# Rope attention as one unrolled pipeline with fp32r stacks in 64-row tiles

## The chip, the cores and the metric

The kernel runs on one core of a Trainium2 chip. The metric is device time in microseconds for one execution of the whole program, which is two transformer layers; the change touches one stage of the first layer. A run's time is the core's. The engines are called TensorE (PE, and PEld for its weight loads), VectorE (DVE), ScalarE (ACT), GpSimd (POOL) and SyncE (SP, which here only issues transfers).

## What is computed

The stage in question is causal attention with rotary positions over one sequence of 2048 tokens, model width 256, 16 heads of width 16:

```python
q = _apply_rope(jnp.einsum('bsd,hkd->bhsk', x, wq.reshape(H, dk, D)), sin, cos)
k = _apply_rope(jnp.einsum('bsd,hkd->bhsk', x, wk.reshape(H, dk, D)), sin, cos)
v = jnp.einsum('bsd,hkd->bhsk', x, wv.reshape(H, dk, D))
scores = jnp.einsum('bhqk,bhsk->bhqs', q, k) / jnp.sqrt(jnp.asarray(dk, x.dtype))
scores = jnp.where(causal, -jnp.inf, scores)
attn = jax.nn.softmax(scores, axis=-1)
out = jnp.einsum('bhqs,bhsv->bqhv', attn, v).reshape(B, S, H * dk)
```

Ahead of it stand the modulation and a normalisation; behind it a routed feed-forward layer, a second layer with decaying linear attention, and a ternary feed-forward layer.

## The kernel before

Tokens lie in 16 tiles of 128, and four tiles make a chunk of 512 (`GN`). The front, `rope_front`, makes q and k for one chunk in each turn, turns them to heads on partitions, and splits each number into three bf16 parts: ScalarE copies the high part (`high_part`), VectorE subtracts (`rests`), ScalarE copies the middle part (`middle_part`), GpSimd subtracts once more (`low_parts`), and SP stores the parts to DRAM (`store_parts`, `qk_parts`). The last chunk's parts are made in a block of their own.

`rope_attention` takes heads in groups of four. Each head has a query stack `qst` and a key stack `kst`: six parts of 16 rows, so that one bf16 matmul over 96 rows adds up the products that a float32 product needs. A load of one group is twelve transfers, six a side (`load_stacks`). Every score is computed twice. Once with queries on partitions, to find the row maximum: one matmul over 96 rows for 128 queries and up to 512 keys (`score_piece`, into one of three banks `PM`), a second matmul that adds the mask on the diagonal, and a reduction on VectorE (`reduce_piece`). The negated maximum of a query is then split into three bf16 parts (`maxima_parts`, on GpSimd), turned by TensorE into rows (`turn_maxima`), and copied by ScalarE into rows 96 to 127 of the query stack (`shift_rows`). The second time keys are on partitions: one matmul over all 128 rows gives score minus maximum (into one of three banks `ST`), and ScalarE takes the exponential of one bank, that is one head, 128 keys and up to 512 queries. GpSimd cuts the diagonal blocks (`affine_select`). The values are float32 matmuls with a stationary tile of 32 columns, one for each of the four heads side by side, which also add up the denominators (`values`, into `AV`). When a chunk's keys are through, ScalarE copies the sums, TensorE turns them, and VectorE normalises.

A step is one group and one chunk `cq` of queries. There are `GT * (cq + 1)` blocks of 128 keys in it, and pieces of 512 keys or, on the diagonal, of 128 to 512. The steps of two groups stand in one hardware loop of two turns (`nc.Fori(0, HGROUPS // 2)`), in this order:

```python
steps = [(0, 3), (1, 3), (0, 2), (0, 1), (1, 2), (0, 0), (1, 1), (1, 0)]
```

`attention_order()` is a planner in Python: it holds a clock for each engine and costs for each operation, and writes out the order in which all engines take maxima ("max"), row copies ("shift"), exponentials ("exp") and turned sums ("turn"). Each engine runs its own list in order, and semaphores tie them together. A turn of the loop ends with a barrier, and the first group of the next turn is loaded at the end of the turn.

Of the kernel before, what the change touches and what calls it, by code (L numbers as in the profile page):

```python
# [23 lines left out]
P = 128  # L24
S = 2048
# [14 lines left out]
Q_PART = (0, 0, 1, 1, 0, 2)  # L40
K_PART = (0, 1, 0, 1, 2, 0)
# [217 lines left out]
def rope_front(nc, bank, x, v_all, ident, eps, mods, parts_dram, ins):  # L259


    with ExitStack() as c:
# [10 lines left out]
        part = sb("part", [P, 4, 3, GN], BF16)  # L273
        rest = sb("rest", [P, 4, GN])
        sem = Stage(nc, c, "rf", *LN_SEMS, "load", "qk", "v", "turned", "vcopy", "high", "rest", "middle",
                    "parts", "store")
# [10 lines left out]
        with nc.Block() as block:  # L287
# [18 lines left out]
            @block.tensor  # L306
            def _(pe):
                norm.tensor(nc, pe, sem)
        sem.clear()
# [5 lines left out]
        def middle_part(a, j):  # L315
            a.wait_ge(sem["rest"], j + 1)
            nc.scalar.copy(part[:, j, 1, :], rest[:, j, :]).then_inc(sem["middle"], 1)

        def rests(v):
            for j in range(4):  # L320
                v.wait_ge(sem["high"], j + 1)
                nc.vector.tensor_tensor(rest[:, j, :], bank[4 + j][:], part[:, j, 0, :],
                                        ALU.subtract).then_inc(sem["rest"], 1)

        def low_parts(gp):
            for j in range(4):
                gp.wait_ge(sem["middle"], j + 1)
                nc.gpsimd.tensor_tensor(part[:, j, 2, :], rest[:, j, :], part[:, j, 1, :],
                                        ALU.subtract).then_inc(sem["parts"], 1)

        def store_parts(sp, g):
            for j in range(4):
# [3 lines left out]
                sp.dma_start(dst, part[:, j]).then_inc(sem["store"], 16)  # L336
            sp.wait_ge(sem["store"], 64)

        def all_parts(a):
            for j in range(5):  # L340
                if j < 4:
                    high_part(a, j)
                if j:
                    middle_part(a, j - 1)

        def turn(g, first=False, last=False):


            with nc.Block() as block:
                @block.vector  # L350
                def _(v):
                    chain = Chain(v, sem["vec"])
                    if not first:
                        rests(v)
# [17 lines left out]
                def _(a):  # L372
                    if not first:
                        all_parts(a)
# [10 lines left out]
                def _(pe):  # L385
# [6 lines left out]
                    for i in range(GT // 2):  # L392
# [13 lines left out]
                        if i == 0 and not first:  # L406
                            pe.wait_ge(sem["rest"], 4)
# [6 lines left out]
                if not first:  # L414
                    @block.gpsimd
                    def _(gp):
                        low_parts(gp)

# [9 lines left out]
        with nc.Block() as block:  # L428
            @block.vector
            def _(v):  # L430
                rests(v)

            @block.scalar
            def _(a):
                all_parts(a)

            @block.gpsimd
            def _(gp):
                low_parts(gp)
# [7 lines left out]
def attention_order():  # L447
# [7 lines left out]

    order = []


    steps = [(0, 3), (1, 3), (0, 2), (0, 1), (1, 2), (0, 0), (1, 1), (1, 0)]
    maxima = [(s, piece) for s, (_, cq) in enumerate(steps) for piece in pieces(cq)]  # L460
    exps = [(s, kb, h) for s, (_, cq) in enumerate(steps) for kb in range(GT * (cq + 1)) for h in range(HG)]
    pe = dve = act = 0.0
    reduced, exped = [], []
    parts, rows = {}, {}
    m = e = shifted = 0
    while e < len(exps):
        s, kb, h = exps[e]
        if shifted < len(steps) and shifted <= s + 1 and parts.get(shifted, 1e9) <= max(pe, act if shifted > s else 0):
            order.append(("shift", shifted))
            pe += 0.3  # L470
            act = max(act, pe) + 2.0
            rows[shifted] = act
            shifted += 1
            continue
        can_m = m < len(maxima) and maxima[m][0] <= s + 2
        can_e = s in rows and (rows[s] <= pe or not can_m)
        if not can_e and not can_m:
# [1413 lines left out]
```

## Time and profile before

| | |
|---|---|
| runs | 1721.62, 1727.81, 1729.54 us |
| median | 1727.81 us |
| profiled execution | 1722.7 us, its span from first to last instruction |
| TensorE busy | 1487.8 us, 86% |
| VectorE busy | 945.4 us, 55% |
| ScalarE busy | 794.6 us, 46% |
| GpSimd busy | 436.4 us, 25% |

The profile is that of one execution, and the rows below are from it. Busy time is time in which an engine had at least one instruction in it. Matmuls overlap in the array, so a TensorE that is shown busy need not be at its peak; where its rate matters, the distance between the starts of neighbouring instructions tells it. Percentages are averages over stages with different limits.

### The profile page before, as it was taken

The page shows a single profiled execution, that of the slowest core. Times are in us where ns is not written, and L with a number is a line of the kernel's source. Part 1 is how long each engine was busy: PE and PEld are TensorE (multiplying, and loading weights), DVE is VectorE, ACT ScalarE, POOL GpSimd, SP SyncE. Part 2 cuts the span into 40 slices and gives each one's busy share as a digit, 9 for nine tenths or more (in the row PEclk, how much of TensorE's full clock was granted, in tenths as well). Part 3 has the DMA queues.
Part 4 walks back from the last instruction along what each step waited for, and adds up shares of the span by engine and source line. Part 5 has one row for each costly group of instructions (what it writes and reads, how often), then busy time and mean ns, then how long its engine had stood idle before and what let it go on. Part 6 is the DMA issues. An engine that isn't in the chain of part 4 may idle for free. (4 is left out here: it accounts for less than half of the span.)

```text
span 1722.7 us, 24608 instructions
## 1 busy us (share of the span) xinstructions
PE 1487.8 (86%) x9108; PEld 1019.2 (59%) x9152; DVE 945.4 (55%) x1871; ACT 794.6 (46%) x1480; POOL 436.4 (25%) x424
## 2 busy tenths in 40 slices
PE   5827999985999997786699999999999999997597
PEld 2511333321233332553698989898988989887477
DVE  4857888622988651466444453535353535356654
ACT  1320677773277776232444444434353444442454
POOL 0240010111001111000343333425161525343233
PEclk8965899997699999898799999999999999998799
DMA  3267000028100006002000000000000000001100
GB/s 148 73 126 96 1 1 1 1 31 105 14 1 1 1 1 75 26 1 80 31 1 31 0 30 0 30 0 0 30 0 30 0 30 0 30 0 49 74 25 25
DMA packets 18922, 51.72 MB, mean 30 GB/s; under 512 B 2851, under 2 KB 9636, under 8 KB 16804
## 3 DMA queue, kind: packets, MB, share of 16 engines
q1 hardware_dynamic: 18852, 50.83, 13.0%
q8 instruction: 39, 0.64, 0.2%
q14 instruction: 31, 0.25, 0.1%
HBM read 40.34 MB, written 10.49 MB: 30 GB/s over the span
## 5 line engine op out<-in xcount | busy, mean ns | idle before, releaser
L580 DVE TENSOR_REDUCE ra_pm<-psum 128x1 f32<-128x512 f32 (+3 forms) x640 | 345.8, 603 | 134.8 <-PE psum L596 68.1
L721 ACT ACTIVATE ra_prob<-psum 128x512 f32<-128x512 f32 (+3 forms) x640 | 294.2, 539 | 109.1 <-PE psum L771 93.6
L593 PE MATMUL psum<-ra_kst,ra_qst 96*128 96x512 bf16 (+3 forms) x640 | 239.2, 402 | 60.9 <-PEq L70 39.7
L771 PE MATMUL psum<-ra_qst,ra_kst 128*128 128x512 bf16 (+3 forms) x596 | 191.3, 352 | 22.6 <-ACT ra_prob L721 20.7
L593 PEld LDWEIGHTS psum<-ra_kst,ra_qst 96*128 96x128 bf16 x640 | 62.8, 100 | 227.0 <-DVE ra_pm L580 148.2
L94 PE MATMUL psum<-h1h,da_wh 128*128 128x512 f32 x384 | 161.7, 421 | 25.3 <-PEq L70 25.3
L745 PE MATMUL psum<-ra_prob,ra_vg 128*32 128x512 f32 (+3 forms) x1280 | 152.1, 547 | 8.5 <-ACT ra_sums L707 6.2
L95 PE MATMUL psum<-h1l,da_wh 128*128 128x512 f32 x384 | 152.9, 398 | 0.0
L96 PE MATMUL psum<-h1h,da_wl 128*128 128x512 f32 x384 | 152.7, 398 | 0.0
L1470 DVE TENSOR_SCALAR da_ktok<-psum,da_kbdec 128x512 f32<-128x512 f32 x64 | 48.1, 751 | 185.7 <-PE psum L1340 185.7
L771 PEld LDWEIGHTS psum<-ra_qst,ra_kst 128*128 128x128 bf16 x640 | 58.4, 98 | 113.3 <-ACT ra_prob L721 79.8
L1440 POOL TENSOR_TENSOR da_ogl<-da_og,da_ogh 128x512 fp32r<-128x512 f32 x64 | 92.7, 1454 | 102.3 <-ACT da_ogh L1296 102.3
L1426 POOL TENSOR_TENSOR da_qd<-da_qT,da_qdec 128x512 f32<-128x512 f32 x64 | 82.3, 1286 | 132.5 <-ACT da_qT L1271 123.3
L664 POOL TENSOR_SCALAR_AFFINE_SELECT ra_prob<-ra_prob 128x512 f32<-128x512 f32 x64 | 40.8, 637 | 282.8 <-ACT ra_prob L721 282.8
L1506 DVE TENSOR_TENSOR da_og<-da_oT,da_gT 128x512 f32<-128x512 f32 x64 | 60.0, 937 | 80.6 <-ACT da_oT L1282 42.9
L1271 ACT ACTIVATE da_gT<-psum 128x512 f32<-128x512 f32 x64 | 38.2, 597 | 130.2 <-PE psum L96 130.2
L1174 POOL TENSOR_TENSOR da_ssum<-da_ssum,da_sq 128x512 f32<-128x512 f32 x56 | 72.4, 1293 | 96.6 <-ACT da_sq L1286 96.6
L1376 PE MATMUL psum<-da_smask,da_v 128*128 128x128 f32 x512 | 96.2, 275 | 0.0
L94 PEld LDWEIGHTS psum<-h1h,da_wh 128*128 128x128 f32 x384 | 73.2, 191 | 37.7 <-issue 27.0
L1379 PE MATMUL psum<-da_qd,da_state 128*128 128x128 f32 x480 | 92.8, 275 | 0.0
L1480 DVE SCALAR_TENSOR_TENSOR da_state<-da_state,da_kbdec,psum 128x128 f32<-128x128 f32 x240 | 83.1, 346 | 13.1 <-PE psum L1362 5.7
L94 PE MATMUL psum<-da_woh,da_ogh 128*128 128x256 f32 x272 | 79.8, 294 | 10.6 <-DVE x L1229 10.2
(230 smaller groups left out, 3085.7 us busy)
## 6 DMA issues: line engine op xcount, KB each, us to landing
first_raw<-in_wpair SPq DMA_DIRECT2D x9, 1024.0 KB, 4.8
ra_qst<-qk_parts SPq DMA_DIRECT2D x30, 256.0 KB, 8.8
ra_kst<-qk_parts SPq DMA_DIRECT2D x30, 256.0 KB, 18.3
qk_parts<-rf_part SPq DMA_DIRECT2D x16, 384.0 KB, 2.7
mod_wm<-in_wmod SPq DMA_DIRECT2D x2, 1536.0 KB, 8.2
x<-in_x SPq DMA_DIRECT2D x1, 2048.0 KB, 14.1
x_saved<-x SPq DMA_DIRECT2D x4, 512.0 KB, 7.4
da_wo_raw<-in_wo SPq DMA_DIRECT2D x8, 256.0 KB, 4.9
```

The source lines that it names most:

```text
L94: nc.tensor.matmul(out, a[0], b[0], start=start, stop=False)
L95: nc.tensor.matmul(out, a[0], b[1], start=False, stop=False)
L96: return nc.tensor.matmul(out, a[1], b[0], start=False, stop=stop)
L580: nc.vector.tensor_reduce(pm[:, s % 2, row, p:p + 1], PM[n % 3][:, 0:w], AX.X, ALU.max).then_inc(sem["red"], 1)
L593: last = nc.tensor.matmul(PM[n % 3][:, 0:w], q, kst[0:TERMS, gi, h, p * GN:p * GN + w], start=True, stop=(p < cq))
L721: nc.scalar.activation(prob[:, b % 2, h, off:GN], ST[e % 3][:, off:GN], ACT.Exp, scale=float(DK) ** -0.5).then_inc(sem["exp"], 1)
L745: last = nc.tensor.matmul(AV[h * VW:(h + 1) * VW, off:GN], vg[:, gi, kb, h, :], prob[:, b % 2, h, off:GN], start=(kb == 0), stop=(kb == GT ...
L771: last = nc.tensor.matmul(ST[e % 3][:, off:GN], kst[:, gi, h, kb * P:(kb + 1) * P], qst[:, gi, h, cq * GN + off:(cq + 1) * GN], start=True ...
L1376: last = nc.tensor.matmul(out, v[:, b, h * D1:(h + 1) * D1], smask[:, n % 2, t, :], start=True, stop=(b == 0))
L1379: last = nc.tensor.matmul(out, state[:, b, :], qd[:, b * P:(b + 1) * P], start=False, stop=True)
L1440: nc.gpsimd.tensor_tensor(ogs[1][:, h, at], og[:, n % 2, :], ogs[0][:, h, at].bitcast(F32), ALU.subtract).then_inc(sem["ogl"], 1)
L1480: nc.vector.scalar_tensor_tensor(state[:, b + 1, :], state[:, b, :], kbdec[:, h, 0:1], DL[:, (b % GT) * P:(b % GT + 1) * P], ALU.mult, ALU ...
```

## The change

Everything is in the front and the attention of the first layer.

- The parts are two fp32r numbers rather than three bf16 numbers. ScalarE makes the high part, VectorE the low part; the middle part and GpSimd's part go. A stack has three parts of 16 rows, 48 rows.
- Two heads share the 128 partitions, one from row 0, one from row 64. Each matmul of a pair uses its own 64 rows. Maxima are taken for a pair at a time, into two of three banks, and reduced bank by bank as before. The mask is two matmuls over 64 rows for each head.
- The negated maximum is two fp32r parts. TensorE turns them into 8 rows, one ScalarE copy takes them to SBUF, and SP writes them into the stacks by four small transfers (`rows0`, `rows1`).
- One exponential takes two banks, that is two heads. There are two such pairs of banks, and four buffers for its results (`NB`) instead of two.
- The loop is gone. Sixteen steps stand in one list, with a new planner. There is no bank for turned sums: shift and turn take a bank of the ring of maxima.
- The first group is loaded in four slices of 512 positions, keys on SP's queue and queries on ScalarE's. The second follows on SP's queue; the third and the fourth are loaded when the group two before has its last values.
- The constant rows of the key stacks are set by GpSimd in the first block of the front.

```diff
-Q_PART = (0, 0, 1, 1, 0, 2)
-K_PART = (0, 1, 0, 1, 2, 0)
+Q_PART = (0, 0, 1)
+K_PART = (0, 1, 0)
...
+            @block.gpsimd
+            def _(gp):
+                for hh in range(2):
+                    nc.gpsimd.memset(stacks[1][hh * 64 + 32:hh * 64 + 64].bitcast(F32), 1.0)
...
+NB = 4
+STEPS = [(0, 0), (0, 1), (0, 2), (0, 3), (1, 3), (1, 2), (1, 1), (1, 0),
+         (2, 0), (2, 1), (2, 2), (2, 3), (3, 3), (3, 2), (3, 1), (3, 0)]
...
+    PM_COL, ST_COL, AV_COL = 0.48 / GN, 0.50 / GN, 0.86 / GN
+    RED, EXP, SEEN = 1 / 960, 1 / 1200, 0.2
...
+        PM, AV = bank[0:3], bank[3]
+        ST = [bank.whole[:, 4:6, :], bank.whole[:, 6:8, :]]
...
+            @block.sync
+            def _(sp):
+                for j in range(GROUPS):
+                    load_side(sp, 1, 0, slice(j * GN, (j + 1) * GN), sem[first_loads[j]])
...
+                load_group(sp, 1)
+                for entry in order:
+                    if entry[0] == "shift":
+                        s = entry[1]
+                        gi, cq = steps[s]
+                        rows = sem[f"rows{s % 2}"]
+                        sp.wait_ge(sem["evac"], s + 1)
+                        if s >= 2:
+                            sp.wait_ge(rows, 64 * (s // 2))
+                        for h in range(HG):
+                            to = (h % 2) * 64 + TERMS
+                            sp.dma_start(qst[to:to + 2, gi % 2, h // 2, cq * GN:(cq + 1) * GN].bitcast(F32),
+                                         srow[2 * h:2 * h + 2, s % 2, :]).then_inc(rows, 16)
+                    if entry[0] == "values":
+                        s, kb = entry[1:]
+                        gi, cq = steps[s]
+                        if s == last_step[gi] and kb == GT * (cq + 1) - 1 and gi + 2 < HGROUPS:
+                            sp.wait_ge(sem["av"], first_block[s + 1])
+                            load_group(sp, gi + 2)
...
+                    for hh in range(2):
+                        v.wait_ge(sem["pm"], 2 * n + hh + 1)
+                        nc.vector.tensor_reduce(pm[:, s % 2, t, 2 * pr + hh, p:p + 1], PM[(at + hh) % 3][:, 0:w], AX.X,
+                                                ALU.max).then_inc(sem["red"], 1)
...
+                        nc.scalar.activation(prob[:, b % NB, 2 * pr:2 * pr + 2, off:GN], ST[e % 2][:, :, off:GN],
+                                             ACT.Exp, scale=float(DK) ** -0.5).then_inc(sem["exp"], 1)
...
+                    for hh in range(2):
+                        on = slice(hh * 64, hh * 64 + TERMS)
+                        out[hh] = take_slot(pe, at + hh)
+                        last[hh] = nc.tensor.matmul(out[hh][:, 0:w], qst[on, gi % 2, pr, cq * GN + t * P:cq * GN + (t + 1) * P],
+                                                kst[on, gi % 2, pr, p * GN:p * GN + w], start=True, stop=(p < cq))
...
+                def scores(s, kb, pr, e):
+                    gi, cq = steps[s]
+                    off = max(0, kb - GT * cq) * P
+                    if kb == 0 and pr == 0:
+                        pe.wait_ge(sem[f"rows{s % 2}"], 64 * (s // 2 + 1))
+                    if e >= 2:
+                        pe.wait_ge(sem["exp"], e - 1)
+                    for hh in range(2):
+                        on = slice(hh * 64, hh * 64 + TERMS + 2)
+                        last = nc.tensor.matmul(ST[e % 2][:, hh, off:GN], kst[on, gi % 2, pr, kb * P:(kb + 1) * P],
+                                                qst[on, gi % 2, pr, cq * GN + off:(cq + 1) * GN],
+                                                start=True, stop=True)
```

## Rows read from the trace of the kernel before

**Rows 1.** View of cores: span and mean granted clock.
```profile
core 0: 1722.7 us, clock 0.925
```
**Rows 2.** Windows: length, busy us (instructions) by engine, granted clock, DMA share, GB/s.
```profile
139.40:180.00 40.60, 38.91 (x96) 9.02 (x97) 39.66 (x74) 2.78 (x4) 3.02 (x6) 0.50 0.62 78
180.00:340.00 160.00, 152.49 (x981) 53.86 (x996) 121.77 (x232) 118.81 (x246) 15.07 (x36) 0.99 0.00 1
340.00:408.00 68.00, 55.20 (x376) 18.31 (x379) 17.57 (x40) 48.20 (x112) 12.12 (x24) 0.95 0.36 47
...
139.40:687.00 547.60, 491.81 (x2900) 161.80 (x2944) 358.10 (x688) 339.47 (x722) 60.44 (x132) 0.90 0.19 24
```
**Rows 3.** Loads of the stacks: first issue in the timeline; landing, key side, then query.
```profile
111.21 2.77 SPq L559 DMA_DIRECT2D ra_qst<-qk_parts  x6
...
DMA to landing us min/median/max: 13.4/18.3/22.3
...
DMA to landing us min/median/max: 4.2/8.8/13.4
```
**Rows 4.** Timeline, end of attention: start, us, engine, line, operation.
```profile
686.60 0.42 DVE L678 TENSOR_TENSOR attn<-psum,ra_rec 128x256 f32 x1
```
**Rows 5.** Timeline of TensorE where only maxima run, four pieces a row.
```profile
169.38 2.40 PE L593 MATMUL psum<-ra_kst,ra_qst 96*128 96x512 bf16 x4
171.78 2.40 PE L593 MATMUL psum<-ra_kst,ra_qst 96*128 96x512 bf16 x4
```
**Rows 6.** Groups by line and shape, 110 to 692: busy us, mean ns | idle.
```profile
L580 DVE TENSOR_REDUCE ra_pm<-psum 128x1 f32<-128x512 f32 x448 | 285.9, 683 | 82.4 <-PE psum L593 66.1 <-PE psum L596 15.7
L721 ACT ACTIVATE ra_prob<-psum 128x512 f32<-128x512 f32 x448 | 234.1, 603 | 80.3 <-PE psum L771 64.8 <-remote 14.7
...
L610 ACT COPY ra_qst<-psum 32x512 bf16<-32x512 bf16 x64 | 36.9, 576 | 89.7 <-PE psum L603 89.0
...
L580 DVE TENSOR_REDUCE ra_pm<-psum 128x1 f32<-128x128 f32 x64 | 17.4, 284 | 37.1 <-PE psum L596 37.1
...
L721 ACT ACTIVATE ra_prob<-psum 128x128 f32<-128x128 f32 x64 | 14.1, 278 | 7.8 <-PE psum L771 7.7
...
L678 DVE TENSOR_TENSOR attn<-psum,ra_rec 128x256 f32 x16 | 6.8, 425 | 2.4 <-DVE ra_rec L676 0.8
...
L676 DVE RECIPROCAL ra_rec<-psum 128x16 f32<-128x16 f32 x16 | 4.0, 253 | 69.0 <-PE psum L788 69.0
```
**Rows 7.** Timeline from a step's final maximum to its row copies.
```profile
175.34 0.22 DVE L584 TENSOR_REDUCE ra_negm<-ra_pm 128x16 f32<-128x64 f32 x1
...
178.48 2.34 ACT L610 COPY ra_qst<-psum 32x512 bf16<-32x512 bf16 x4 [37.79 <-PE psum L603]
```
**Rows 8.** Timelines of TensorE: plain f32 (front), values (attention), fp32r (second layer).
```profile
92.97 1.88 PE L397 MATMUL psum<-rf_wqk,rf_hT 128*128 128x512 f32 x4
...
562.81 1.07 PE L745 MATMUL psum<-ra_prob,ra_vg 128*32 128x512 f32 x8
563.80 0.39 PE L593 MATMUL psum<-ra_kst,ra_qst 96*128 96x512 bf16 x1
...
905.72 0.39 PE L94 MATMUL psum<-h1h,da_wh 128*128 128x512 f32 x1
905.95 0.40 PE L95 MATMUL psum<-h1l,da_wh 128*128 128x512 f32 x1
```
**Rows 9.** Timeline: the front's first block, its last parts, a memset of a stack.
```profile
25.59 1.28 ACT L137 ACT_TABLE_LOAD   x1 [2.41 <-PEq L70]
...
32.97 0.50 PEld L397 LDWEIGHTS psum<-rf_wqk,rf_hT 128*128 128x128 f32 x2 [1.94 <-issue]
...
102.80 4.49 POOL L328 TENSOR_TENSOR rf_part<-rf_rest,rf_part 128x512 bf16<-128x512 f32 x4 [10.99 <-ACT rf_part L317]
...
104.25 0.69 DVE L322 TENSOR_TENSOR rf_rest<-psum,rf_part 128x512 f32<-128x512 f32 x1 [0.31 <-ACT rf_part L313]
...
111.18 6.92 POOL L632 MEMSET ra_kst<- 32x8192 bf16 x1 [3.89 <-PEq L614]
```

More of the change, by code:

```diff
@@ L272, in rope_front @@
         turned = sb("turned", [P, GT, 2 * D])
[L273 to L276, printed above, removed]
+        part = sb("part", [P, 4, 2, GN], F32R)
+        sem = Stage(nc, c, "rf", *LN_SEMS, "load", "qk", "v", "turned", "vcopy", "high", "parts", "store")
         heads = 2 * D // DK
@@ L456, in attention_order @@
     order = []
-    steps = [(0, 3), (1, 3), (0, 2), (0, 1), (1, 2), (0, 0), (1, 1), (1, 0)]
-    maxima = [(s, piece) for s, (_, cq) in enumerate(steps) for piece in pieces(cq)]
-    exps = [(s, kb, h) for s, (_, cq) in enumerate(steps) for kb in range(GT * (cq + 1)) for h in range(HG)]
     pe = dve = act = 0.0
[L463 to L468, printed above, removed]
+    free = []
@@ new lines, in attention_order, with take_sums, sums_ready @@
+    exped = []
+    exp_done, av_done = {}, {}
+    parts, rows, sums = {}, {}, {}
+    m = e = b_av = 0
+    shifted = summed = turned = 0
+    def take_sums():
+        nonlocal act, summed
+        last = first_block[summed + 1] - 1
+        order.append(("sums", summed))
+        act = max(act, av_done[last] + SEEN) + 0.5
+        sums[summed] = act
+        summed += 1
+    def sums_ready():
+        if summed < len(steps) and turned > summed - 2 and first_block[summed + 1] - 1 in av_done:
+            return av_done[first_block[summed + 1] - 1] + SEEN
+        return None
@@ L527, in rope_attention @@
+    return order
+def rope_attention(nc, bank, v_all, attn, ident, stacks, parts_dram, ins):
+    steps = STEPS
+    order = attention_order(steps)
     with ExitStack() as c:
         sb = lambda n, s, dt=F32: c.enter_context(nc.sbuf_tensor(f"ra_{n}", s, dt))
-        kst = sb("kst", [P, 2, HG, S], BF16)
-        qst = sb("qst", [P, 2, HG, S], BF16)
+        qst, kst = stacks
         vg = sb("vg", [P, 2, TILES, HG, VW])
-        prob = sb("prob", [P, 2, HG, GN])
-        sums = sb("sums", [P, GN])
@@ L599, in turn_maxima @@
[L599 to L611 removed]
+        last_step = {gi: s for s, (gi, _) in enumerate(steps)}
@@ new lines, in load_side @@
+        def load_side(eng, side, g, at, done):
+            dst, parts = ((qst, Q_PART), (kst, K_PART))[side]
+            for j, which in enumerate(parts):
+                src = parts_dram[side, which, g * (HG * DK):(g + 1) * (HG * DK), at]\
+                    .rearrange("(pair hh r) s -> hh r pair s", hh=2, r=DK)
+                for hh in range(2):
+                    to = hh * 64 + j * DK
+                    eng.dma_start(dst[to:to + DK, g % 2, :, at].bitcast(F32), src[hh]).then_inc(done, 16)
@@ L614, in rope_attention, with load_group @@
+        def load_group(sp, g):
+            for side in range(2):
+                load_side(sp, side, g, slice(0, S), sem[f"load{g}"])
         with nc.Block() as block:
```

602 lines of the change are left out of this document (305 added, 297 removed).

## Prediction

> **What bounds the kernel now.** I read the view of cores first: one core, 1722.7 us at a mean granted clock of 0.925 [rows 1]. Then the windows by stage [rows 2]. The attention stage runs from the first load at 111.21 [rows 3] to the last normalisation at 686.60 + 0.42 = 687.0 [rows 4]: 576 us, a third of the span, and nothing behind it is touched by the change except by starting earlier. Inside it no engine is the bound all the time, and that is what the reader is to see: while only maxima run (139.4 to 180) VectorE is busy 39.66 of 40.6 us and ScalarE 2.78; in the mixed stretch (180 to 340) TensorE is busy 152.49 of 160, VectorE 121.77, ScalarE 118.81; in the tail (340 to 408) VectorE has 17.57 of 68 and ScalarE 48.20. The second turn of the loop repeats the three. Summed over the 547.6 us of both turns VectorE is busy 358 and ScalarE 339 [rows 2], so the stage loses about 190 us against its busiest evacuating engine: two leads, two tails, and a mixed stretch that TensorE limits. Before it stand 28 us of loads (111.21 to about 139.4) in which TensorE and ScalarE have nothing to do.
>
> **The work of each engine after, step by step.**
>
> *VectorE.* The reductions stay: 640, of the same widths, each on one bank. Four of 512 come every 171.78 - 169.38 = 2.40 us, 0.60 each [rows 5]; the 128-wide one is 683 - 284 = 0.40 us shorter [rows 6], 0.20, and 384 and 256 lie on the line at 0.47 and 0.33. 448 x 0.60 + 64 x (0.47 + 0.33 + 0.20) = 333 us. Sixteen normalisations of 0.253 + 0.425 [rows 6] are 11, sixteen final maxima of 0.22 [rows 7] 3. Together 347.
>
> *ScalarE.* One exponential of 512 takes 603 ns, of 128 278 ns [rows 6], so 0.846 ns a column. In a run they cost 234.1/448 = 0.523 us and 14.1/64 = 0.220. A second bank adds its columns alone: 0.523 + 0.433 = 0.956 for two full banks, 0.33, 0.53 and 0.74 for the cut ones. 224 x 0.956 + 32 x 1.60 = 265 us. The 64 row copies of 36.9 us [rows 6] become 16 (I keep 0.58 each, 9 us); the sums stay at about the same. Together 285, against 339.
>
> *TensorE.* The stacks are fp32r. The later layers' products with the fp32r tiles `h1h` and `h1l` start 905.95 - 905.72 = 0.23 us apart at 512 columns [rows 8]: one pass, as for bf16. If the two 64-row tiles of a pair run at once, a pair costs 0.23: 224 x 0.23 + 32 x (0.17 + 0.115 + 0.06) = 63 us for maxima and 63 for scores; the masks two more rounds of 128 columns in 128 pairs, 14. The values are untouched: a full block holds the engine from 562.81 to 563.80, 0.99 us [rows 8], the change of tile shape included, and cut ones by columns about 0.78, 0.56, 0.35: 112 x 0.99 + 16 x 1.69 = 138. Transposes, 128 of about 0.11, 15. Together 293. No row shows two row tiles at once. The bounds: at once, 293; one after the other, 293 + 126 = 419. The nearest row is the values' own: eight records of four heads in four column tiles take 1.07 us [rows 8], where four records of two plain f32 products take 1.88 [rows 8], so tiles of one array do overlap. I take 293.
>
> The Trainium skill speaks against part of that: "TensorE: Matmul & The Clock Gate", section on packing small matmuls, gives four row tiles 3.07 times the speed instead of four. By that rate, as an estimate, a pair would cost 0.30 us instead of 0.23 and TensorE 330 us, still under VectorE's 347 but with little room. No run here shows it yet.
>
> So VectorE becomes the bound at 347 us, if it is kept fed. TensorE works its list in order, and a values block of 0.99 us between two pairs is longer than one reduction of 0.60 with three banks in the ring, so VectorE will wait at times. Bounds: nothing, and its idle share in today's mixed stretch, (160 - 121.77)/160 = 24%, where TensorE was the bound. TensorE would now be busy about 84% of VectorE's time, so I take 10%: 347/0.90 = 386 us (347 to 457).
>
> **The start.** In the front the stacks' constant rows are set by two POOL memsets of 32 x 8192 in the first block. Today's of that shape takes 6.92 us [rows 9]; two are 13.8, in a block that lasts from 25.59 to 32.97 [rows 9], so it ends about 7 us later (some 21, if the memset, now of four-byte numbers, goes by bytes; I take elements). Taken out are ScalarE's middle parts and POOL's low parts: POOL ends at 102.80 + 4.49 = 107.29, while VectorE's last subtraction ends at 104.25 + 0.69 = 104.94 [rows 9], so about 2.4 us in the last block and some 0.9 in each of four turns, where VectorE no longer alternates with two copies: 6. The sum is +1 us: loads begin at about 112.
>
> Then the loads. Today's twelve, 3.15 MB, issued from 111.21, land in order (the query side after 4.2 to 13.4 us, the key side after 13.4 to 22.3 [rows 3]): one queue, served in turn, 3.15 MB in 26 us or 121 GB/s. After the change the first group goes in four slices of 512 positions, keys on SP's queue, queries on ScalarE's. The first slice, 0.79 MB, needs about 6.5 + 2.5 us, so maxima begin at 121 rather than 139.4. But SP issues all of the first group's keys and all of the second group's stacks, before the four row copies that the first step's scores wait for, and those copies go down the same queue. Ahead of them and beside them lie 1.57 + 1.57 + 3.15 = 6.3 MB: 52 us at 121 GB/s, 26 if a second queue doubles the rate, so the rows land at 112 + 52 + 3 = 167, or 141. I take 158, nearer the rate shown. TensorE meets those scores in its list after step 0's maxima (6.4 us of VectorE) and those that fit into the turn of the rows: from the final maximum at 175.34 to the end of the first row copy at 178.48 + 0.58 is 3.7 us [rows 7], plus a landing of 3 to 4; about 13 us of maxima in all. Behind the wait stand all further maxima. So the pipeline runs on from 158 as if it had begun at 145; today the same point is 139.4. The early start is eaten by the queue, and the 28 us of loading are not won.
>
> **Later loads.** The third and fourth groups' stacks (3.15 MB, 26 us each) go onto SP's queue when the group two before has its last values. Step 3's exponentials (28 us of ScalarE, 7 us after its maxima) and step 4's maxima (35 us) end together, so it is a toss whether step 4's row copies stand ahead of the load or behind it; the same at step 9. Behind it, TensorE stands some 20 us. Bounds 0 and 40; I take one, 20.
>
> **The tail.** Maxima end before exponentials: the last three small steps leave ScalarE about 20 us behind, and then come the last values, sums and normalisation, an estimate of 5 us from two copies of 0.58, transposes and a normalisation of 0.68 [rows 6], with their waits. I take 25.
>
> **The sum.** 145 + 386 + 20 + 25 = 576 against 687: 111 us less. 1722.7 - 111 = 1612 on the profiled execution, the span being the only time it has; the median of the runs is 1727.8, 5 us above, so I give 1616. Under 0.5% (9 us) a measurement can't tell this kernel's times apart.
>
> **The rivals.**
>
> *Row tiles one after the other.* Then TensorE has 419 us, at today's share of the mixed stretch (152.49/160) 440; 145 + 440 + 20 + 15 (a shorter tail, since ScalarE keeps up) = 620, 67 less: 1661. For it: VectorE frees one bank at a time, 0.60 us apart, so the second of a pair may be let go only when the first is nearly through. Against it: then VectorE is the bound anyway.
>
> *No queue stall and little waiting.* The two queues carry double, so the rows land at 141 or earlier, and VectorE waits 4% of its time: 130 + 360 + 0 + 25 = 515, 172 less: 1556. For it: 24 of the transfers go over a second queue. Against it: the order of landing [rows 3].
>
> *Slower: TensorE loses its clock.* While only maxima ran, the granted clock was 0.50, with TensorE shown busy 38.91 of 40.6 us; in the mixed stretch it was 0.99 [rows 2]. A stage bound by VectorE, with fewer and shorter matmuls, could sit at 1.2 GHz. Its 293 us would be 586, with 5% idle 617: 145 + 617 + 20 + 15 = 797, 110 more: 1838. It decides from about two thirds of TensorE's work at the lower level on (145 + 490/0.95 + 25 = 687). Against it: scores and values now join the maxima nearly everywhere, and no stretch with them was below 0.95 [rows 2].
>
> *fp32r at the price of plain f32.* Two plain products take 1.88 us, 0.94 each; pairs at that price make 126 us into 515 and TensorE 682: 145 + 682/0.95 + 35 = 898, 211 more: 1939. The spacing of 0.23 us [rows 8] nearly excludes it.
>
> **How the numbers follow.** VectorE-bound with some stall: 0.62, 1575 to 1645 on its own. Serial row tiles: 0.15. Without stalls: 0.14. Clock: 0.06. Plain f32's price: 0.01. A remainder of 0.02 for effects that cancel. The time is the likeliest's, 1616. From 1550 to 1670 the first three lie inside, 0.85 or so with their spread. Faster 0.91, same 0.02, slower 0.07.
>
> **What would show it.** Right: VectorE over 85% busy through the middle of attention, from about 160 to 490; pairs of fp32r matmuls starting together or within 0.05 us; ScalarE's two-bank exponential near 1.04 us; a hole on TensorE of 20 us or more between the first maxima and about 158, ending with a transfer of `qst`; perhaps another after the loads of groups three and four. Wrong: row tiles 0.23 us apart with TensorE busy throughout, a granted clock at 0.5 in the middle, or rows that land 3 us after their issue while loads are in flight.

## The result and the profile after

The changed kernel takes 1749.4 us (median of four, 1741.4 to 1754.8) against 1725.0 us for the one before on the same chip: a ratio of 1.014, with a 95% interval of 1.011 to 1.018. The forecast was 1616 us, so its sign is wrong too.

The view of cores:

```profile
core 0: 1739.6 us, clock 0.889
```

Windows over the attention stage and three parts of it (length, busy us and instructions of PE, PEld, DVE, ACT, POOL, granted clock, DMA share, GB/s):

```profile
114.20:705.00 590.80, 512.36 (x3200) 214.45 (x3200) 366.09 (x690) 287.51 (x353) 55.13 (x102) 0.78 0.16 23
...
217.90:245.30 27.40, 26.55 (x176) 9.91 (x178) 15.37 (x29) 20.65 (x24) 1.91 (x3) 0.81 0.00 1
245.30:270.60 25.30, 23.28 (x78) 10.97 (x72) 22.25 (x39) 1.21 (x4) 1.06 (x3) 0.57 0.01 2
270.60:304.90 34.30, 33.96 (x242) 12.43 (x242) 21.24 (x39) 28.39 (x32) 1.91 (x3) 0.92 0.00 1
```

The stage runs from the first load at 114.21 to the last normalisation at 704.59 + 0.42 = 705.0:

```profile
114.21 0.82 SPq L627 DMA_DIRECT2D kst<-qk_parts  x2
...
704.59 0.42 DVE L731 TENSOR_TENSOR attn<-psum,ra_rec 128x256 f32<-128x256 f32 x1
```

That is 590.8 us where it was 576 [rows 3, 4], and it starts 3.0 us later: 18.0 us later at its end, against a difference of the two spans of 1739.6 - 1722.7 = 16.9 [rows 1]. VectorE had about the same work as before and ScalarE less (366 and 288 busy us, where they had 358 and 339 in the 547.6 us behind the loads [rows 2]), so the loss is waiting. The three lower windows show its shape. For 27.4 us there are 24 exponentials and 29 reductions, then for 25.3 us no exponential and 36 reductions (39 instructions of VectorE with the others), then 34.3 us with 32 exponentials and 39 reductions. The stage alternates like this to its end, in steps that grow from 8 to 32 exponentials and shrink again.

I call a stretch between two exponentials that is longer than 4 us a gap and the rest between the first and the last exponential mixed stretches, and count gaps, reductions and exponentials from the single instructions of the trace. After: exponentials run from 155.7 to 701.6, with ten gaps of 194.8 us in all (240 reductions, the final ones of a step among them) and 351.2 us of mixed stretches, 1.10 us for each two-bank exponential. Before: exponentials from 181.5 to 683.3, one gap of 57.2 us, 444.5 us mixed, 1.39 for two one-bank exponentials. So the first exponential comes 26 us earlier and the mixed stretches are 93 us shorter, but the gaps take 138 us more.

The groups of the profile page (busy us, mean ns of one | idle before them and what ended most of it) and the widest shape of the two evacuations, that is of the work by which VectorE and ScalarE empty TensorE's output banks:

```profile
L716 DVE TENSOR_REDUCE ra_pm<-psum 128x1 f32<-128x512 f32 (+3 forms) x640 | 353.9, 604 | 193.5 <-PE psum L796 107.5
L764 ACT ACTIVATE ra_prob<-psum 128x1024 f32<-128x1024 f32 (+3 forms) x320 | 269.7, 895 | 158.7 <-PE psum L818 157.1
...
L790 PEld LDWEIGHTS psum<-kst,qst 48*128 48x128 f32 x640 | 113.2, 227 | 200.5 <-DVE ra_pm L716 138.8
L818 PE MATMUL psum<-qst,kst 50*128 50x512 f32 (+3 forms) x640 | 143.6, 466 | 50.2 <-DMA qst<-ra_srow 43.1
```
```profile
L716 DVE TENSOR_REDUCE ra_pm<-psum 128x1 f32<-128x512 f32 x448 | 282.2, 683 | 97.6 <-PE psum L790 83.3 <-PE psum L796 12.8
L764 ACT ACTIVATE ra_prob<-psum 128x1024 f32<-128x1024 f32 x224 | 217.2, 1022 | 133.7 <-PE psum L818 132.7
```

Both evacuating engines wait, 193.5 and 158.7 us, and most of that for TensorE. TensorE's weight loads for maxima wait in turn 138.8 us for VectorE to have read a bank; a part of that is hidden under matmuls that still run. And TensorE waits 43.1 us for row copies (L818 on `ra_srow`), 36.7 of it in three holes:

```profile
154.89 1.22 PE L818 MATMUL psum<-qst,kst 50*128 50x512 f32 x4 [13.27 <-DMA qst<-ra_srow]
...
335.27 1.22 PE L818 MATMUL psum<-qst,kst 50*128 50x512 f32 x4 [13.08 <-DMA qst<-ra_srow]
...
464.22 1.22 PE L818 MATMUL psum<-qst,kst 50*128 50x512 f32 x4 [10.39 <-DMA qst<-ra_srow]
```

And the timeline of a mixed stretch at full clock, two blocks long:

```profile
231.14 0.50 PE L790 MATMUL psum<-kst,qst 48*128 48x512 f32 x2
...
231.47 0.40 PE L818 MATMUL psum<-qst,kst 50*128 50x512 f32 x2
231.67 1.29 DVE L716 TENSOR_REDUCE ra_pm<-psum 128x1 f32<-128x512 f32 x2 [0.63 <-PE psum L790]
...
232.48 1.06 PE L835 MATMUL psum<-ra_prob,ra_vg 128*32 128x512 f32 x8
...
233.48 0.50 PE L790 MATMUL psum<-kst,qst 48*128 48x512 f32 x2
...
233.81 0.66 PE L818 MATMUL psum<-qst,kst 50*128 50x512 f32 x4
...
234.01 1.29 DVE L716 TENSOR_REDUCE ra_pm<-psum 128x1 f32<-128x512 f32 x2 [1.05 <-PE psum L790]
...
235.39 0.50 PE L790 MATMUL psum<-kst,qst 48*128 48x512 f32 x2
```

Each block (one pair of maxima, two pairs of scores, one values block) takes 1.91 to 2.34 us and gives VectorE 1.29 us of work. A group's step needs two pairs of maxima for each block. The second one of each is what fills the gaps. VectorE is busy in them (22.25 of 25.30 us) and idle in the mixed stretches (busy 15.37 of 27.40 and 21.24 of 34.30).

### The profile page after: what moved, and what is told of

Read it like the earlier page. It is cut to its first block and busy times, and to the rows that moved or that the text cites. A ratio compares the mean times of both kernels' runs of the same rounds, so it can differ in the third digit from the quotient of the medians.

```text
span 1739.6 us, 24703 instructions
## 1 busy us (share of the span) xinstructions
PE 1505.3 (87%) x9408; PEld 1070.3 (62%) x9408; DVE 950.4 (55%) x1869; ACT 733.5 (42%) x1095; POOL 415.7 (24%) x377
## 5 line engine op out<-in xcount | busy, mean ns | idle before, releaser
L716 DVE TENSOR_REDUCE ra_pm<-psum 128x1 f32<-128x512 f32 (+3 forms) x640 | 353.9, 604 | 193.5 <-PE psum L796 107.5
L764 ACT ACTIVATE ra_prob<-psum 128x1024 f32<-128x1024 f32 (+3 forms) x320 | 269.7, 895 | 158.7 <-PE psum L818 157.1
L790 PE MATMUL psum<-kst,qst 48*128 48x512 f32 (+3 forms) x640 | 240.1, 539 | 33.6 <-DMA qst<-qk_parts 19.4
L790 PEld LDWEIGHTS psum<-kst,qst 48*128 48x128 f32 x640 | 113.2, 227 | 200.5 <-DVE ra_pm L716 138.8
L818 PE MATMUL psum<-qst,kst 50*128 50x512 f32 (+3 forms) x640 | 143.6, 466 | 50.2 <-DMA qst<-ra_srow 43.1
L94 PE MATMUL psum<-h1h,da_wh 128*128 128x512 f32 x384 | 161.2, 420 | 25.3 <-PEq L70 25.3
L835 PE MATMUL psum<-ra_prob,ra_vg 128*32 128x512 f32 (+3 forms) x1280 | 164.2, 587 | 1.3 <-POOL ra_prob L693 1.1
L818 PEld LDWEIGHTS psum<-qst,kst 50*128 50x128 f32 x640 | 67.7, 210 | 115.4 <-ACT ra_prob L764 61.9
```

Source lines behind the costliest of these rows:

```text
L94: nc.tensor.matmul(out, a[0], b[0], start=start, stop=False)
L716: nc.vector.tensor_reduce(pm[:, s % 2, t, 2 * pr + hh, p:p + 1], PM[(at + hh) % 3][:, 0:w], AX.X, ALU.max).then_inc(sem["red"], 1)
L764: nc.scalar.activation(prob[:, b % NB, 2 * pr:2 * pr + 2, off:GN], ST[e % 2][:, :, off:GN], ACT.Exp, scale=float(DK) ** -0.5).then_inc(sem ...
L790: last[hh] = nc.tensor.matmul(out[hh][:, 0:w], qst[on, gi % 2, pr, cq * GN + t * P:cq * GN + (t + 1) * P], kst[on, gi % 2, pr, p * GN:p * ...
L818: last = nc.tensor.matmul(ST[e % 2][:, hh, off:GN], kst[on, gi % 2, pr, kb * P:(kb + 1) * P], qst[on, gi % 2, pr, cq * GN + off:(cq + 1) * ...
L835: last = nc.tensor.matmul(AV[h * VW:(h + 1) * VW, off:GN], vg[:, gi % 2, kb, h, :], prob[:, b % NB, h, off:GN], start=(kb == 0), stop=(kb ...
```

## The experiments

Theories. **A**: the planner's order. The planner never waits for two free banks of the ring of three while something else can be issued, so a block passes one pair of maxima and the rest runs later with ScalarE idle. A also had a second half, that the ring of three banks is what forces this. **B**: the half clock in the gaps and at the start of the stretches behind them. **C**: the row copies that stand behind the loads on SP's queue. After the first run C was restated as **C2**: the row copies wait in the DMA engines that a load keeps busy, whatever the queue.

**Loads on ScalarE's queue.**
```diff
-                load_group(sp, 1)
...
-                            sp.wait_ge(sem["av"], first_block[s + 1])
-                            load_group(sp, gi + 2)
...
+                load_group(a, 1)
...
                         nc.scalar.copy(sums[:, s % 2, :], AV[:]).then_inc(sem["avs"], 1)
+                        gi = steps[s][0]
+                        if s == last_step[gi] and gi + 2 < HGROUPS:
+                            load_group(a, gi + 2)
```


> Theories. A (order and ring): a pair of maxima needs two of the three banks at once and a values block does not fit between two pairs, so that each block of exponentials passes one pair of maxima, and the rest of the maxima run afterwards with ScalarE idle (230 us of such stretches in the changed kernel). B (clock): the half clock that is granted in those stretches and at the start of the following ones is what costs. C (queue): the row copies that wait behind the group loads on SP's queue (43 us of TensorE's waits end on them) are what costs. This kernel issues the later loads on ScalarE's queue, so that SP's queue holds the first load and the row copies alone. C expects about 1709 us (1749 less some 40), TensorE's waits on row copies under 5 us; A expects the holes gone but most of their time lost again in the maxima that are left over, 1725 to 1745, with the stretches without exponentials still over 190 us; B expects 1740 to 1750.

1746.4 us, ratio 1.014 (1.011 to 1.017): no gain. Of the holes 39.8 us stayed. The DMA view from 136 to 162 us (queue: packets, MB, share) and the hole at its end:

```profile
q10 hardware_dynamic: 694, 3.29, 102.7%
q1 hardware_dynamic: 39, 0.03, 1.1%
```
```profile
158.39 1.22 PE L815 MATMUL psum<-qst,kst 50*128 50x512 f32 x4 [16.42 <-DMA qst<-ra_srow]
```

The row copies had q1 to themselves, 0.03 MB beside 3.29 MB on q10. Issued from 138.97 to 141.58 us, they let TensorE go only at 158.39, when q10 had 0.44 MB left to move. C has the place wrong: it is not the queue. This run doesn't test C's size.

**Maxima doubled.**
```diff
+                        for _ in range(1 if (s, piece) in alone else 0):
+                            nc.tensor.matmul(out[hh][:, 0:w], qst[on, gi % 2, pr, cq * GN + t * P:cq * GN + (t + 1) * P],
+                                             kst[on, gi % 2, pr, p * GN:p * GN + w], start=True, stop=True)
```


> Each matmul of maxima that lies in a run of three or more without an exponential between them is issued twice with the same output, so that TensorE has more to do in the stretches where only maxima run; the results are the same. B expects the granted clock in these stretches and in the first 5 us after them to rise from 0.50 towards 1.00 and the time to fall by about 30 us, to some 1720. A expects that the stretches stay as long, since VectorE's two reductions of 0.60 us set their pace, and the time within 10 us of 1749. If the clock does not rise, the run says nothing on B.

1761.1 us, 1.022 (1.020 to 1.025). The clock of a gap went from 0.57 to 0.64 (256.9 to 283.9 us of this run), so B was not tested; the doubled matmuls cost some 12 us.

**The order alone.**
```diff
-    PM_COL, ST_COL, AV_COL = 0.48 / GN, 0.50 / GN, 0.86 / GN
+    PM_COL, ST_COL, AV_COL = 0.466 / GN, 0.466 / GN, 0.86 / GN
-        at, _, _, kind = min((c for c in some if c[0] <= soonest), key=lambda c: (c[1], c[2]))
+        at, _, _, kind = min((c for c in some if c[0] <= soonest + (0.4 if c[3] == "max" else 0.0)),
+                             key=lambda c: (c[1] - (0.5 if c[3] == "max" else 0.0), c[2]))
-            pe = at + (GN - off(b_av)) * AV_COL + 0.14
+            pe = at + (GN - off(b_av)) * AV_COL + 0.35
```


> The instructions are the same, only their order differs: the planner is given the measured prices (a maxima or score matmul 0.466 us for 1024 columns' worth as the trace shows it, a values block 0.35 us more) and may wait 0.4 us for a free pair of banks. A expects a gain where more pairs of maxima run inside the stretches with exponentials: 10 to 40 us, to 1710 to 1740, and if it is the ring of three banks rather than the order that binds, within 10 us of 1749. B expects what the idle stretches' share gives, at most 15 us. C expects no change (1745 to 1755).

1719.3 us, 0.996 (0.994 to 0.999): 30 us less than the changed kernel, as A said. Gaps 125.8 us, mixed stretches 385.8, with 47.1 us of waits for row copies still in it.

**Four banks of maxima, scores in three single banks.**
```diff
-        PM, AV = bank[0:3], bank[3]
-        ST = [bank.whole[:, 4:6, :], bank.whole[:, 6:8, :]]
+        PM, AV = bank[0:4], bank[4]
+        ST = bank[5:8]
...
+                        for hh in range(2):
+                            a.wait_ge(sem["sc"], e + 1)
+                            nc.scalar.activation(prob[:, b % NB, 2 * pr + hh, off:GN], ST[e % 3][:, off:GN],
+                                                 ACT.Exp, scale=float(DK) ** -0.5).then_inc(sem["exp"], 1)
+                            e += 1
```


> One part undone: scores in three single banks with one exponential a head, as many exponentials as before the change (640 of 512 columns or fewer), and the bank that this frees goes to the maxima, four banks, so that two pairs can stand at once; the order is the planner's with the prices and the patience of the run with the order alone. A expects the maxima to run inside the stretches with exponentials, those without to fall from 230 us to under 100, and the stage from 591 to between 450 and 510 us: 1610 to 1670 in all. B expects the same direction but only what the clock gives, 1715 to 1735. C expects 1745 to 1755. A theory by which the two-bank exponential carries the gain of the change expects a loss: 320 more exponentials' fixed cost, by the two forms' durations (two times 0.53 to 0.69 against 1.02), 10 to 110 us.

1746.0 us, 1.014 (1.011 to 1.017), 27 us more than with the order alone: the expectation of A missed by 76 us. The gaps did shrink, to 83.5 us, but the mixed stretches grew to 450.1, 1.41 us for two exponentials instead of 1.21. TensorE's weight loads for maxima waited less for VectorE than with the order alone, those for scores more for ScalarE (order alone, then this run; us in all, times, longest):

```profile
PEld psum L791 <- DVE ra_pm L717: 152.5, 275, 1.7
...
PEld psum L819 <- ACT ra_prob L765: 30.7, 52, 1.0
```
```profile
PEld psum L822 <- ACT ra_prob L767: 106.3, 208, 1.2
...
PEld psum L793 <- DVE ra_pm L718: 101.3, 160, 1.7
```

So a fourth bank is worth less than what it costs to take it from the scores. A's second half falls as it was put, since the order alone gets more maxima into the mixed stretches with three banks. Whether three banks still cost time is not settled: what a fourth would give that is taken from nothing was not tried.

**Loads behind the row copies.**
```diff
-                load_group(sp, 1)
...
                                          srow[2 * h:2 * h + 2, s % 2, :]).then_inc(rows, 16)
+                        if s == 0:
+                            load_group(sp, 1)
+                        for gi in range(HGROUPS - 2):
+                            if s == last_step[gi] + 1:
+                                sp.wait_ge(sem["av"], first_block[s])
+                                load_group(sp, gi + 2)
```


> The run with the loads on ScalarE's queue left the holes (39.8 us of TensorE's waits end on row copies; copies alone on SP's queue still landed as the load ended), so the queue was the wrong place: C is restated as C2, the row copies wait in the 16 DMA engines that the load keeps busy. Here the changed kernel issues each load behind a step's row copies instead of ahead of them (the second group's behind those of step 0, the others behind those of the first step of the next group), everything on SP's queue as before. C2 expects TensorE's waits on row copies under 5 us and the time 25 to 40 us lower, 1709 to 1724. A expects the holes gone and most of the time kept as a gain, since in a hole nothing of the pipeline can run, but the stretches without exponentials still near 190 us. A rival (maxima run in the holes, so that they are lost again later) expects 1735 to 1750.

1723.1 us, 1.000 (0.998 to 1.002): 26 us less than the changed kernel. Waits on row copies fell to 19.8 us, not under the 5 that C2 expected (10.3 of them in one hole). The first exponential came at 144.2 instead of 155.7; the gaps stayed at 185.5 us with 241 reductions. So the holes are real time, and with more than half of these waits gone the changed kernel equals the one before.

**Order and late loads together, three variants.** The first is the two edits. The second has fillers, three ahead of each pair in a gap and twelve ahead of a step's first scores:
```diff
+                def fill(out, n):
+                    for _ in range(n):
+                        nc.tensor.matmul(out, idm[:, 0, :], mask[:], start=True, stop=True)
...
+                        if hh == 0 and (s, piece) in alone:
+                            fill(out[0][:, 0:2 * P].rearrange("p (j w) -> p j w", j=2), 3)
...
+                        fill(ST[e % 2][:, 0, 0:2 * P].rearrange("p (j w) -> p j w", j=2), 12)
```
The third splits each exponential in two, with waits and banks as they are:
```diff
-                        nc.scalar.activation(prob[:, b % NB, 2 * pr:2 * pr + 2, off:GN], ST[e % 2][:, :, off:GN],
+                        nc.scalar.activation(prob[:, b % NB, 2 * pr, off:GN], ST[e % 2][:, 0, off:GN],
+                                             ACT.Exp, scale=float(DK) ** -0.5)
+                        nc.scalar.activation(prob[:, b % NB, 2 * pr + 1, off:GN], ST[e % 2][:, 1, off:GN],
```


> The order of the run with the order alone (1719) and the late loads together. TensorE waited 47 us on row copies in that run, two holes of over 20 us each. C2 expects 1675 to 1690; if the holes hide other waits, 1700 to 1715. This is also the version that is to beat both kernels.

> The kernel with order and late loads, and in front of each pair of maxima that runs without exponentials three bf16 matmuls of 128 rows, 128 columns of weights and 256 columns, whose output the pair overwrites, and twelve of them before the first scores of each step; the results are the same. The doubled maxima left the clock at 0.50 in those stretches, so theory B was not tested there. B expects the granted clock to rise towards 1.00 in the stretches of maxima alone and in the first 5 us after them, and the time to fall by 20 to 50 us against the kernel without the fillers. A expects within 10 us of it, or a loss of up to 20 us if the fillers hold up the pairs. If the clock stays at 0.50, B stays untested again.

> The kernel with order and late loads, with each exponential of two banks split into two of one bank, waits and banks as they are: the one-exponential-over-two-banks part undone by itself. Worked out from the rows, 512 columns took 0.53 us in a run and 1024 took 0.97 to 1.02: ScalarE has 320 x 0.04 to 0.10 = 13 to 32 us more to do. A expects 5 to 30 us slower than with two banks; if ScalarE is never the one waited for, no difference (within 5 us).

Plain: 1701.2 us, 0.987 (0.983 to 0.991), where C2 expected 1675 to 1690. One hole was left, because the new order turns the rows of step 9 before step 7's values are through, and the fourth group's load stood ahead of them:

```profile
435.94 0.80 PE L818 MATMUL psum<-qst,kst 50*128 50x512 f32 x2 [23.43 <-DMA qst<-ra_srow]
```

Fillers: 1696.8 us, 0.983 (0.979 to 0.987). Split exponentials: 1703.6 us, 0.989 (0.985 to 0.992). Neither can be told from the plain one: the exponential over two banks is worth 2.4 us here, if anything. The last run also says that the split is not what slowed the run with four banks; what is left are its three single score banks and the order planned for them. Whether a pair's two matmuls that no longer start together cost it, or a head that waits for its bank, was not separated.

**The last load one step later, and fillers in the gaps only.**
```diff
-                            if s == last_step[gi] + 1:
-                                sp.wait_ge(sem["av"], first_block[s])
+                            if s == last_step[gi] + 1 + gi:
+                                sp.wait_ge(sem["av"], first_block[last_step[gi] + 1])
```


> Order and late loads as before, with the fourth group's load behind the row copies of step 9 instead of those of step 8: in the run before, that load was issued ahead of the row copies of step 9, which the order wants early, and the hole of 23.4 us at 411 to 437 us stayed. C2 expects the hole gone and 1675 to 1682 (1701 less some 23). If the hole is not the load's, 1698 to 1704.

> The same with three fillers in front of each pair of maxima that runs without exponentials, none in step 0 and none before a step's first scores. With fillers the granted clock over 160 to 310 us was 0.92, 0.88, 0.93 instead of 0.60, 0.77, 0.87, and the time fell by only 4.5 us, so B is thought to be worth little. B expects still 15 to 30 us under the kernel without fillers once the fillers that delay the first scores are gone; A expects within 8 us of it.

Plain: 1674.8 us (1673.7 to 1676.8), 0.971 (0.969 to 0.972), the version that beats both kernels: 51 us under the one before. With fillers: 1673.9 us, 0.970 (0.967 to 0.974). Windows of the same step's mixed stretch and of the gap ahead of it, plain and then with fillers (24 reductions in either gap):

```profile
240.00:257.80 17.80, 16.04 (x58) 7.22 (x52) 15.46 (x27) 1.24 (x4) 1.06 (x3) 0.63 0.00 1
257.80:298.90 41.10, 39.99 (x262) 16.23 (x258) 31.55 (x56) 28.75 (x32) 1.84 (x5) 0.87 0.00 1
```
```profile
245.30:262.10 16.80, 15.01 (x88) 7.93 (x82) 15.55 (x27) 1.19 (x3) 1.05 (x3) 0.96 0.01 2
262.10:303.50 41.40, 40.37 (x262) 16.73 (x260) 31.46 (x56) 28.75 (x32) 1.74 (x5) 0.85 0.00 1
```

The gap's clock rose from 0.63 to 0.96 and the gap shrank by 1 us: in the gaps B falls as a large cost. The fillers take TensorE time of their own, so what a full clock without them would give stays open. In the mixed stretch this run doesn't test B, since the clock there stayed (0.87 and 0.85). The earlier run, with fillers ahead of the scores too, does. Its mixed stretch of step 2, and that of its plain version:

```profile
211.00:238.70 27.70, 26.74 (x196) 10.75 (x198) 22.02 (x41) 20.81 (x24) 1.91 (x3) 0.98 0.01 1
```
```profile
213.00:242.90 29.90, 29.16 (x196) 12.26 (x197) 22.25 (x41) 20.98 (x24) 1.91 (x3) 0.86 0.01 1
```

The clock was 0.98 instead of 0.86 and the stretch 2.2 us shorter. Over all mixed stretches it was 0.96 instead of 0.89, and they took 380.9 us instead of 388.9, while the gaps took 133.7 instead of 128.6. So the clock costs some us in the mixed stretches, 8 by this pair, and not the tens that B expects.

The timeline of a mixed stretch of the plain version shows what the order does:

```profile
284.75 0.44 PE L790 MATMUL psum<-kst,qst 48*128 48x384 f32 x2
...
285.13 0.71 PE L818 MATMUL psum<-qst,kst 50*128 50x512 f32 x4
285.35 2.22 DVE L716 TENSOR_REDUCE ra_pm<-psum 128x1 f32<-128x384 f32 x4 [0.52 <-PE psum L796]
...
285.67 0.79 PE L790 MATMUL psum<-kst,qst 48*128 48x512 f32 x2
...
286.39 1.07 PE L835 MATMUL psum<-ra_prob,ra_vg 128*32 128x512 f32 x8
...
287.38 0.50 PE L790 MATMUL psum<-kst,qst 48*128 48x512 f32 x2
...
287.72 0.63 PE L818 MATMUL psum<-qst,kst 50*128 50x512 f32 x4
...
288.19 0.97 PE L790 MATMUL psum<-kst,qst 48*128 48x512 f32 x2
288.66 0.18 PEld L790 LDWEIGHTS psum<-kst,qst 48*128 48x128 f32 x1 [0.52 <-DVE ra_pm L716]
```

Two pairs of maxima now stand in each block: 2.63 us from 284.75 to 287.38, of which VectorE works 2.22 without a break, where a block of the changed kernel had 1.29 of 1.91 to 2.34. The second pair of a block is slower than the first: its other head waits for a bank (288.66), so the two matmuls start 0.47 us apart and not together.

**Half of each reduction**, on the changed kernel with late loads. The maxima are those of the first half of each piece's columns; the others are left out.
```diff
-                        nc.vector.tensor_reduce(pm[:, s % 2, t, 2 * pr + hh, p:p + 1], PM[(at + hh) % 3][:, 0:w], AX.X,
+                        nc.vector.tensor_reduce(pm[:, s % 2, t, 2 * pr + hh, p:p + 1], PM[(at + hh) % 3][:, 0:w // 2], AX.X,
```


> The changed kernel with late loads and its own order, VectorE's reductions reading half of their columns (the other half of the scores is left out of the maxima). It tells what sets the stretches of maxima alone (199 us of the stage in the run with late loads, 264 reductions, so 1.4 to 1.5 us a pair) and the mixed ones. If it is VectorE: 0.33 instead of 0.60 a reduction, some 0.5 us less a pair, 60 to 75 us less in those stretches, 5 to 15 in the mixed ones, 1640 to 1660. If it is TensorE at the half clock: at least 0.43 us for each pair and the chain of the shift unchanged, most of the stretches stay, 1700 to 1720. The mixed stretches should keep 1.1 us an exponential in either case, since there the order and not VectorE binds (theory A).

1687.5 us, 0.977 (0.975 to 0.979): 36 us less, between the two forecasts, with 12 us of row-copy waits come back (32.2 for 19.8). The durations of VectorE's reductions add up to 246 us instead of 390, 144 less; the gaps fell from 185.5 to 160.0 us, the mixed stretches from 354.6 to 343.5. A quarter of what VectorE was spared reached the time: with this order its rate sets a part of the gaps (25.5 us), and the mixed stretches little (11.1 us).

**Prices without patience.** The 1674.8 kernel, with the planner's rule put back and its prices kept.
```diff
-        at, _, _, kind = min((c for c in some if c[0] <= soonest + (0.4 if c[3] == "max" else 0.0)),
-                             key=lambda c: (c[1] - (0.5 if c[3] == "max" else 0.0), c[2]))
+        at, _, _, kind = min((c for c in some if c[0] <= soonest), key=lambda c: (c[1], c[2]))
```


> The kernel of 1674.8 with the planner's prices put right but without its patience (it may no longer wait 0.4 us for a pair of banks of maxima): its order again passes one pair of maxima a block in most blocks, as the changed kernel's does. If the planner's wrong prices made the order poor, 1670 to 1690. If its rule did (never wait for a pair of banks while something else can be issued), as A says, 1715 to 1735, near the changed kernel with late loads (1723).

1721.7 us, 0.998 (0.996 to 0.999): 47 us more than with the rule, and level with the late loads alone (1723.1). So the prices by themselves do nothing that could be measured, and putting in the rule gives the 47 us. The rule has two halves, a wait of up to 0.4 us and a preference of 0.5 us for maxima among what is ready, which were not separated; nor was it run with the old prices. Gaps 186.1 us, mixed 351.2: the mixed stretches as in the changed kernel, the gaps as with late loads.

## Why the prediction was wrong

*The step that failed* is "VectorE will wait at times ... I take 10%: 347/0.90 = 386 us (347 to 457)". Measured on the changed kernel, from the forecast's start at 145 to the last reduction at 682.5, less the two later holes (13.08 + 10.39), it is 514 us: VectorE idle for 32% (1 - 347/514). The sign that was named for it, VectorE over 85% busy in the middle, reads 65% from 160 to 490, and 123.40 of 184.30 us, 67%, in this window of the changed kernel:

```profile
155.70:340.00 184.30, 162.18 (x862) 68.01 (x864) 123.40 (x224) 75.38 (x92) 12.89 (x25) 0.71 0.15 18
```

The upper bound was too low as well. It was the idle share of the old mixed stretch, where VectorE had 232 instructions beside 246 of ScalarE [rows 2], nearly one reduction for each exponential of one head. In the new order most blocks pass one pair: 39 reductions stand beside 32 exponentials of two heads each (270.60 to 304.90). The forecast never looked at how many pairs the planner puts there. It named the very thing (a values block of 0.99 us between pairs, three banks) and gave it a tenth. The miss of the stage's end, 705.0 for 576, is 129 us; this term is 514 - 386 = 128 of it. Of these, the runs show 47 to be the planner's rule: the kernels of 1721.7 and 1674.8 us have the same instructions and loads and differ in the order alone. Which cause the rest has stays open (below).

*VectorE's own work*: nearly right. A reduction alone takes 683 ns as before, but the forecast priced all at the 0.60 of a run, and a pair that stands alone takes 1.29 for two (231.67): the reductions were busy 353.9 us for the forecast's 333, VectorE in the stage 366 for 347.

*ScalarE*: right. 1022 ns for two banks, 217.2/224 = 0.97 in a run (0.956 forecast). But it was worth nothing that could be measured: 2.4 us by the split run.

*TensorE's row tiles*: right. Two pairs of scores of 512 columns took 0.63 us together (287.72 in the 1674.8 us version) where one pair took 0.40 (231.47 in the changed kernel), so a second pair adds 0.23 us, the forecast's price, and the two tiles of a pair run at once where both banks are free. The estimate by the Trainium skill ("TensorE: Matmul & The Clock Gate", packing small matmuls) was 0.30 a pair, from its figure for four row tiles; two row tiles took 0.23 here, so the estimate did not come. Two things were left out of the price. The first pair behind a values block holds TensorE 0.33 us (231.14 to 231.47, 287.38 to 287.72). And of the 320 pairs of maxima of the changed kernel, 160 start within 0.05 us of each other and 141 are 0.2 us or more apart, while 304 of the 320 pairs of scores start together.

*The start*: right in size. The loads began at 114.21 (112 forecast), the hole ended at 154.89 (158); it was 13.27 us long where its sign was 20 or more. Its reason was half wrong: the copies wait in the DMA engines that the load keeps busy, and a queue of their own doesn't help.

*Later loads*: 23.5 us for the 20 forecast, in part by luck: one hole of 20 was taken, and two came, of 13.08 and 10.39. *The tail*: 705.0 - 682.5 = 22.5 for 25.

*The rivals.* Plain f32's price did not come. Serial row tiles came for part of the maxima, for the reason given there (VectorE frees one bank at a time); what that cost in time no run shows. The slower one had the clock as its mechanism. The clock did fall (0.78 over the stage, 0.57 in a gap, 0.90 before [rows 2]), but the fillers that raised it gave 4.5 us and 0.9 us, neither clear of the noise; the kernel was slower for another reason. No rival had the order in it.

*The sum that is left.* 1674.8 us is still 59 us over the forecast. Its stage ends at 639.0 where 576 was forecast: first exponential at 143.3, last reduction at 608.2, tail 31. Between them lie 465 us for VectorE's 347, 25% idle, the forecast's upper bound. 103.0 us of the 465 are gaps, nearly all in the rising steps, where a step has more maxima than the step ahead of it has blocks to hide them; what a longer look ahead would give was not tried. But VectorE is mostly busy in the gaps (15.46 of 17.80 us) and idle in the mixed stretches (busy 31.55 of 41.10, where TensorE is shown busy 39.99). There it waits for TensorE's values blocks and TensorE's second pair waits for VectorE's banks; that this is what the rest of the term consists of is read from the timeline and not shown by a run.

## What to carry to other kernels

When one list of instructions feeds two evacuating engines, count from the list how much work of each goes by in one period of the slowest block, before taking any engine as the bound: here a rule that never waited for a pair of banks cost 47 us, while the cheaper exponential gave nothing that could be measured. Issue a bulk load right behind the small transfers that somebody waits for, and check again after every change of order, since the order moves the small ones too (a hole of 23.4 us for one load one step too early).

## What the runs showed of the hardware that was not expected

Row copies of 4 KB on a queue of their own, with 0.03 MB beside 3.29 MB on another queue, landed some 17 us after their issue, when the other queue had 0.44 MB left: a hole of 16.42 us instead of 13.27 on one queue. Issued ahead of the load, in the 1674.8 us version, the same copies cost TensorE a wait of 0.8 us.

In one stretch of maxima alone the granted clock was 0.57, near the lower of its two levels (0.5, that is 1.2 GHz), with TensorE shown busy 23.28 of 25.30 us, and with those 48-row matmuls doubled it was 0.64. In the better order it was 0.63 in such a stretch, and 0.96 with three bf16 matmuls of 128 rows by 256 columns ahead of each pair. The stretch took about the same time, 17.80 and 16.80 us.
